# Twelve matmuls of a chunk in another order: by operand pair instead of by accumulator bank

## What was changed

Within a chunk the loops over the banks and over the operand pairs are exchanged. Before, each bank takes its three products one after the other. After, h_lo x hi is done for all four banks, then h_hi x hi for all four, then h_hi x lo for all four. The wait for `lo_written` moves from behind the second matmul to behind the eighth. In chunk 0 of a group the wait for `y_ready[k]` stands before the first product of each bank, as before; those are now the first four matmuls. The number of matmuls, their operands, and the signal at the end stay.

```diff
                     pe.wait_ge(hi_written, g * CHUNKS + (c + 1))
+                    for h_part in (h_lo, h_hi):
+                        for k in range(ACC_BANKS):
+                            if c == 0 and h_part is h_lo:
+
+                                pe.wait_ge(y_ready[k], g + FREE)
+                            nc.tensor.matmul(acc[k][:, 0:BANK_W], h_part[:, c, :],
+                                             hi_ring[:, r, k * BANK_W:(k + 1) * BANK_W],
+                                             start=(c == 0 and h_part is h_lo), stop=False, skip_group_check=True)
+
+                    pe.wait_ge(lo_written[s], g * LOADS + (c // A_SLOTS + 1 + FREE))
                     for k in range(ACC_BANKS):
-                        cols = slice(k * BANK_W, (k + 1) * BANK_W)
-                        if c == 0:
-
-                            pe.wait_ge(y_ready[k], g + FREE)
-                        nc.tensor.matmul(acc[k][:, 0:BANK_W], h_lo[:, c, :], hi_ring[:, r, cols],
-                                         start=(c == 0), stop=False, skip_group_check=True)
-                        nc.tensor.matmul(acc[k][:, 0:BANK_W], h_hi[:, c, :], hi_ring[:, r, cols],
-                                         start=False, stop=False, skip_group_check=True)
-                        if k == 0:
-
-                            pe.wait_ge(lo_written[s], g * LOADS + (c // A_SLOTS + 1 + FREE))
-                        last = nc.tensor.matmul(acc[k][:, 0:BANK_W], h_hi[:, c, :], lo_ring[:, r, cols],
+                        last = nc.tensor.matmul(acc[k][:, 0:BANK_W], h_hi[:, c, :],
+                                                lo_ring[:, r, k * BANK_W:(k + 1) * BANK_W],
                                                 start=False, stop=False, skip_group_check=True)
                     last.then_inc(chunk_used[r], 1)
```

## What the kernel has to compute

```python
h = item_feat @ W_item.T + b_item            # 10000 x 128
b = relu(layernorm(x)) @ W_user.T + b_user   # 10000 x 128
out = x + relu(adj @ h + b)                  # adj is 10000 x 10000, float32
```

## The kernel as it stood

| | |
|---|---|
| time, median of 3 runs | 1181.97 us (1181.82 to 1182.75) |
| the profiled execution's own time | 1181.82 us |
| its span | 1179.6 us |
| TensorE matmul (PE) busy | 1159.4 us, 98% |
| TensorE weight load (PEld) busy | 943.9 us, 80% |
| VectorE (DVE) busy | 963.6 us, 82% |
| ScalarE (ACT) busy | 817.3 us, 69% |
| HBM traffic | 352 GB/s over the span |
| chain that ended last | PE 97%, issue 1%, ACT 1% |

### Its profile

The page is one execution under the profiler, slowest core; times in us unless marked ns, Lnnn a source line. Parts: engine busy times, 40 slices in busy tenths (PEclk is TensorE's granted clock), DMA queues, the critical chain, the costliest instruction groups (busy, mean ns, idle before and its releaser), DMA issues.

```text
span 1179.6 us, 15068 instructions
## 1 busy us (share of the span) xinstructions
PE 1159.4 (98%) x5098; PEld 943.9 (80%) x5098; DVE 963.6 (82%) x652; ACT 817.3 (69%) x533; POOL 20.5 (2%) x44
## 2 busy tenths in 40 slices
PE   7999999999999999999999999999999999999998
PEld 5778888887888888878888887888888878888886
DVE  1468888888888887888888888888887889888886
ACT  1368778666777776677777666777776667667764
POOL 0000000000000000000000000000000000000000
PEclk9999999999999999999999999999999999999999
DMA  6289999999999999999999999999999999999993
GB/s 257 105 301 374 368 365 365 364 371 386 382 364 351 370 367 371 387 358 391 357 366 371 356 388 374 377 354 371 366 368 368 390 360 386 371 360 358 358 392 131
DMA packets 61079, 416.32 MB, mean 353 GB/s; under 512 B 7342, under 2 KB 8440, under 8 KB 60516
## 3 DMA queue, kind: packets, MB, share of 16 engines
q1 hardware_dynamic: 58404, 406.31, 90.1%
q0 software_dynamic: 2624, 9.22, 2.3%
HBM read 410.38 MB, written 5.12 MB: 352 GB/s over the span
## 4 chain that ended last, share of the span: by engine, by line
PE 97%; issue 1%; ACT 1%; DMA 0%; DVE 0%; DVEq 0%; SPq 0%; ACTq 0%
PE acc L480 30%; PE acc L473 30%; PE acc L475 30%; PE spare L434 3%; PE acc L465 1%; PE spare L428 1%; PE spare L454 1%; PE spare L460 1%; ACT hi_ring L275 1%; DMA y<-in_item_t 0%; DVE y L386 0%; PE acc L487 0%; ACT h_rem L284 0%; DVEq L91 0%; DVEq L385 0%
## 5 line engine op out<-in xcount | busy, mean ns | idle before, releaser
L333 DVE TENSOR_TENSOR lo_ring<-a_ring,hi_ring 128x2000 fp32r<-128x2000 f32 x390 | 868.4, 2240 | 159.2 <-ACT hi_ring L275 159.1
L275 ACT CAST hi_ring<-a_ring 128x2000 fp32r<-128x2000 f32 x390 | 727.3, 1868 | 303.2 <-PE acc L480 302.8
L473 PE MATMUL acc<-hi_ring,h_lo 128*128 128x500 f32 x1560 | 618.0, 396 | 6.9 <-DVE y L386 4.5
L480 PE MATMUL acc<-lo_ring,h_hi 128*128 128x500 f32 x1560 | 608.8, 390 | 0.2
L475 PE MATMUL acc<-hi_ring,h_hi 128*128 128x500 f32 x1560 | 605.5, 388 | 0.0
L473 PEld LDWEIGHTS acc<-hi_ring,h_lo 128*128 128x128 f32 x1560 | 293.6, 188 | 71.7 <-DVE y L386 7.8
L480 PEld LDWEIGHTS acc<-lo_ring,h_hi 128*128 128x128 f32 x1560 | 293.4, 188 | 66.3 <-DVE lo_ring L333 6.9
L475 PEld LDWEIGHTS acc<-hi_ring,h_hi 128*128 128x128 f32 x1560 | 293.6, 188 | 62.5 <-issue 4.6
L338 DVE TENSOR_TENSOR h_lo<-spare,h_hi 128x512 fp32r<-128x512 f32 (+1 forms) x20 | 13.6, 678 | 39.8 <-ACT h_hi L285 39.8
L285 ACT CAST h_hi<-spare 128x512 fp32r<-128x512 f32 (+1 forms) x20 | 11.5, 574 | 41.7 <-PE spare L434 41.7
L434 PEld LDWEIGHTS spare<-wi,a_ring 128*128 128x128 f32 (+1 forms) x126 | 27.8, 324 | 7.1 <-issue 7.1
(11 more groups left out here) (36 smaller groups left out, 168.4 us busy)
## 6 DMA issues: line engine op xcount, KB each, us to landing
a_ring<-in_adj_tiles SPq DMA_DIRECT2D x390, 1000.0 KB, 6.8
rows<-in_x_rows POOLq DMA_DIRECT2D x20, 250.0 KB, 7.5
out_t<-y POOLq DMA_DIRECT2D x16, 250.0 KB, 5.7
a_ring<-in_item_t SPq DMA_DIRECT2D x3, 1024.0 KB, 10.7
y<-in_item_t SPq DMA_DIRECT2D x1, 1024.0 KB, 5.3
out_t<-y SPq DMA_DIRECT2D x4, 250.0 KB, 2.2
a_ring<-in_item_t SPq DMA_DIRECT2D x1, 904.0 KB, 14.2
a_rem<-in_adj_rem SPq DMA_DIRECT2D x20, 31.2 KB, 4.3
```

The lines of the kernel that those rows point to most:

```text
L275: nc.scalar.copy(hi_ring[:, r, :], a_ring[:, s, 0:GROUP_W]).then_inc(hi_written, 1)
L333: nc.vector.tensor_tensor(lo_ring[:, r, :], a_ring[:, s, 0:GROUP_W], hi_ring[:, r, :], ALU.subtract).then_inc(lo_written[s], 1)
L473: nc.tensor.matmul(acc[k][:, 0:BANK_W], h_lo[:, c, :], hi_ring[:, r, cols], start=(c == 0), stop=False, skip_group_check=True)
L480: last = nc.tensor.matmul(acc[k][:, 0:BANK_W], h_hi[:, c, :], lo_ring[:, r, cols], start=False, stop=False, skip_group_check=True)
```

## Timing with the edit

The edit cost 0.63% of the run time.

| | before | after |
|---|---|---|
| time, median (lowest to highest) | 1182.36 us (1181.82 to 1184.46) | 1190.02 us (1189.57 to 1190.93) |
| span of the profiled execution | 1179.6 us | 1187.5 us |
| mean granted TensorE clock | 0.999 | 0.996 |
| TensorE matmul busy | 1159.4 us | 1166.6 us |
| VectorE busy | 963.6 us | 963.8 us |

The ratio is 1.0063, 95% interval 1.0049 to 1.0078. The change makes the kernel 7.7 us slower. The forecast was +4.2 us, 1186.1 us; the measured time lies above its range.

The account below looks back on a forecast made before the run. The prediction took TensorE, busy at the full clock, to bound the kernel: about 0 from the steady part plus 1.04 us at four group boundaries, +4.2 us, gave 1186.1 us, between 1180.5 and 1189.0.

Parts of the forecast that it names:

- Waiting for the banks: Chunk 0 behind group boundaries: TensorE asks for bank 3 as its fourth product; 1.04 us more, four times, +4.2 us.
- The clock: Chunk 0 behind the wait: nine slots of 0.225 us assumed, the full-clock cost; no fall of the clock forecast.
- The later wait for lo_ring relaxes something that nobody waits for: Wait for remainders within each chunk: moving it later gains nothing, as no producer makes TensorE wait.
- The steady part gives about 0: Chunks away from group boundaries: fewer weight changes and more bank changes cost nothing beyond the 10 ns reading; about 0.
- The strongest way to the other side: All 390 chunks: repeated weights save 3 ns each, giving back 7.0 us, 1179.2 us; faster by over 0.2% had chance 0.13.

## Review

### Why the prediction was wrong

The change made the kernel slower, as forecast, but by 7.7 us where 4.2 us were forecast. The loss arises where a new group of users begins, in its first chunk, four times: TensorE asks for all four banks in its first four matmuls, waits while VectorE still empties them, and behind this its clock falls to half in some of the cases. The step that failed is the size of this price: the forecast let nine slots of 0.225 us follow the wait, and at two of the four boundaries the slots were 0.415 us. The boundaries cost 7.3 us (4.3 waiting, 3.1 clock, less 0.1) of the 7.9 us between the two profiled executions, and the forecast had only the first.

**Waiting for the banks: right.** The forecast followed VectorE, which frees one of four banks every 0.61 us, and TensorE, which after the change asks for all four in its first four matmuls; it gave 1.04 us more for each of four boundaries. At the two boundaries without a drop of the clock chunk 0 grew from 2.83 to 3.90 and 3.91 us, 1.075 us each.

**The clock: missing, and the main cause of the error.** At a boundary TensorE stands idle for 1.1 us, and then has for about 1.8 us only one matmul of 500 columns for each bank that VectorE frees, every 0.585 us. The forecast took the full clock for granted behind this. In the profiled execution it was at half for about 3.4 us behind two of the four boundaries, where matmuls came every 0.415 us instead of 0.226, 1.55 us more each. Putting only the first chunk of each group back in the old order gave 1181.76 us against 1182.16 us of the kernel before (ratio 0.9994, 0.9985 to 1.0004); changing only that chunk gave 1190.16 us, all of the loss. With seven useless matmuls in the gaps at each boundary, and the same wait for the banks, the clock stayed at 1.00 and the kernel took 1187.59 us, although those matmuls cost it about 1.6 us in the first group (an estimate, seven slots of 0.225 us). So it is the idle time that brings the drop, and the 1.1 us ahead of the first matmul alone, which the kernel before has too, brought none. Whether the gaps between the next matmuls would do it alone, no run shows, nor why only some of the boundaries have it.

Over the timed executions the clock cost somewhat more than in the profiled one, about 4.0 us: 1190.02 less the 1181.76 us with the first chunk alone in the old order is 8.3 us, of which 4.3 are the wait; and the 2.4 us gained by the added matmuls with the 1.6 us that they cost make 4.0 too. That would be two or three drops in an execution, an estimate. The mean clock of the timed executions fits it, 0.995 or 0.996, with the lower value in the longer ones, but there is no trace of them.

The Trainium skill, "TensorE: Matmul & The Clock Gate", Part 1, tells that the array's clock has two levels that follow how busy it has recently been, and that the moment at which it rises differs from run to run. The trace agrees on the levels, half the clock and the full one. On the moment it shows something alike for the fall: with only the first chunk changed the drops came at the second and third boundary, with the whole change at the first and third.

**"The later wait for lo_ring relaxes something that nobody waits for": wrong.** `lo_ring` holds the remainders that VectorE makes, and TensorE's wait for one now stands behind the eighth matmul of a chunk instead of the second. It gave back 4.0 us. In the kernel before, four chunks in each of the first four groups took 3.33 us instead of 3.08, since VectorE was late with the remainder behind its layer norm work. With the wait put back to the early place the kernel took 1185.55 us, 3.8 us more than with it late. The forecast looked for idle time before matmuls, and read from 99.96 us busy in 100 that nobody waits. But a matmul record is 0.39 us long and its slot 0.225, so it hides any gap under 0.16 us and part of every longer one. The 16 waits stood in the trace of before, at the weight loads: 6.9 us in all. That VectorE has slack was true of the average, 82% busy, and not of the chunks with the layer norm. Nor does a DMA share of 0.97 speak for slack; that the transfers were in time is seen at ScalarE, which rounds their tiles: of its 303.2 us of idle time ahead of these roundings, 302.8 us were waits for TensorE.

The Trainium skill, "Perfetto Trace Analysis", section "Tensor Engine Instruction (MATMUL, LD_WEIGHTS)", says that the profiler computes the end of a matmul and does not observe it. The trace agrees: one weight load waited 0.42 us for VectorE, the matmul ahead of it had a slot of 0.38 us instead of 0.23, and no idle time was shown between the matmuls.

**The steady part gives about 0: wrong, but cancelled.** The forecast took neither the order of the weights nor the change of bank to cost anything. But chunks 2 to 77 of each group, without those four, cost 4.1 us more in all. A chunk near the end of a group, which has nothing but its twelve matmuls, takes 2728 ns instead of 2711, which is 1.4 ns for each matmul and far below the 10 ns at which two start times were compared. The reasons given for no effect were half right: adding a whole chunk into one bank in the new order left the last 24 chunks at 66.39 us, and one set of weights for all in the old order left them at 66.01 us, so neither a change of bank nor a repeat of weights matters. What does is open. That this cost and the 4.0 us of the wait are nearly equal is chance; the forecast of the sum outside the boundaries was right only through it.

**The strongest way to the other side** was that repeated weights save 3 ns each. With one set of weights in the whole chunk, in the old order, these chunks at the end of a group still take 2711 ns: they save nothing.

### What to carry to other kernels

When matmuls are reordered across accumulators, look at the chunk that first writes each bank: an order that asks for all banks at once must wait for the last one to be emptied, and one chunk in 78 decided the whole outcome here. Price such a wait twice, as idle time and as a risk that TensorE's clock falls to half behind it; work that keeps TensorE busy there, even useless work, can pay for itself (here it won back 2.4 of 7.7 us), and better is the order that still has work for the banks already free, as the kernel before has it. And judge whether TensorE waits by the distance between starts and by its weight loads, not by its busy share.

### What the runs showed of the hardware

- The clock fell at only two of four boundaries that look alike, and at different ones in two kernels whose chunk 0 is the same. One drop cost 1.4 to 1.6 us.
- Where nothing waits, pipelined matmuls of 500 columns keep their time closely: a chunk of twelve took 2711 ns on average over chunks 56 to 76 in each of the five groups of the kernel before, 2728 ns in each of the five after. Single chunks lie between 2692 and 2724 ns before, and between 2716 and 2735 ns after.
- A weight load was issued for every matmul, also where the weights were those already loaded, and a chunk with twelve equal loads was no faster than one with eight changes (2711 ns both).
